# A recurrent kernel: input products moved ahead of the time loop, and TensorE's time steps written as a hardware loop

**Profiler page.** The page is one execution under the profiler, slowest core; times in us unless marked ns, Lnnn a source line. Parts: engine busy times, 40 slices in busy tenths (PEclk is TensorE's granted clock), DMA queues, the critical chain, the costliest instruction groups (busy, mean ns, idle before and its releaser), DMA issues.

```text
span 3897.7 us, 307384 instructions
## 1 busy us (share of the span) xinstructions
PE 3572.1 (92%) x127757; PEld 3388.6 (87%) x127757; DVE 3071.1 (79%) x19466; ACT 1730.2 (44%) x14974; POOL 2305.7 (59%) x8762
## 2 busy tenths in 40 slices
PE   3999989999999999999999999999999999999987
PEld 3999988899898988999988998899999999899963
DVE  7877877777787877877777787788877778777876
ACT  3444444444444444444444444444444444444443
POOL 0666656666666666666666666666666666666642
PEclk7999999999999999999999999999999999999998
DMA  4000000000000000000000000000000000000001
GB/s 163 5 5 5 5 5 5 5 5 5 5 6 5 5 5 5 5 5 5 5 5 5 5 5 5 5 5 5 6 5 5 5 5 5 5 5 5 6 4 43
DMA packets 9266, 39.61 MB, mean 10 GB/s; under 512 B 524, under 2 KB 568, under 8 KB 7736
## 3 DMA queue, kind: packets, MB, share of 16 engines
q1 hardware_dynamic: 7776, 19.92, 1.4%
q10 hardware_dynamic: 88, 0.02, 0.0%
HBM read 15.75 MB, written 4.19 MB: 5 GB/s over the span
## 4 chain that ended last, share of the span: by engine, by line
PE 67%; DVE 11%; issue 10%; ACT 7%; POOL 5%; DMA 1%; DVEq 0%; SPq 0%; ACTq 0%; POOLq 0%
PE psum L1115 34%; PE psum L1088 23%; PE psum L1073 9%; ACT tpart L514 3%; POOL term L401 2%; DVE psum L890 2%; POOL sums L405 2%; ACT tfull L516 2%; DVE gates L775 2%; DVE tpart L832 1%; PE psum L1220 1%; DVE gates L769 1%; ACT qhat L521 1%; DVE psum L878 1%; ACT rz L481 1%
## 5 line engine op out<-in xcount | busy, mean ns | idle before, releaser
L1115 PE MATMUL psum<-tpart,cpl 128*128 128x32 f16 x65536 | 2025.7, 176 | 99.6 <-issue 80.9
L1115 PEld LDWEIGHTS psum<-tpart,cpl 128*128 128x128 f16 x65536 | 1814.8, 96 | 170.0 <-issue 117.3
L1088 PE MATMUL psum<-hpart,whh 128*128 128x32 f16 x49344 | 1520.6, 176 | 72.7 <-issue 56.2
L1088 PEld LDWEIGHTS psum<-hpart,whh 128*128 128x128 f16 x49344 | 1372.2, 96 | 97.8 <-issue 83.8
L514 ACT ACTIVATE tpart<-psum 128x8 f16<-128x8 f32 x4096 | 703.7, 178 | 1179.8 <-DVE psum L890 1145.4
L890 DVE TENSOR_REDUCE psum<-psum 128x8 f32<-128x24 f32 x4096 | 726.2, 189 | 325.8 <-PE psum L1115 245.0
L832 DVE SCALAR_TENSOR_TENSOR tpart<-tfull,tpart 128x8 f16<-128x8 f32 x4098 | 717.1, 178 | 147.0 <-ACT tfull L516 11.6
L401 POOL TENSOR_TENSOR term<-coef,qhat 128x32 f32<-128x32 f32 (+1 forms) x1536 | 431.0, 281 | 552.4 <-ACT qhat L521 551.5
L516 ACT ACTIVATE tfull<-psum 128x8 f32<-128x8 f32 x4096 | 688.1, 175 | 0.0
L878 DVE SCALAR_TENSOR_TENSOR psum<-cub,sums 128x16 f32<-128x16 f32 x1536 | 309.6, 202 | 228.7 <-POOL sums L405 147.6
L405 POOL TENSOR_TENSOR sums<-sums,term 128x32 f32<-128x32 f32 (+1 forms) x1536 | 410.3, 267 | 120.3
(11 more groups left out here) (167 smaller groups left out, 3642.4 us busy)
## 6 DMA issues: line engine op xcount, KB each, us to landing
xrow<-in_x_dram SPq DMA_DIRECT2D x4, 1024.0 KB, 13.4
out_dram<-space SPq DMA_DIRECT2D x16, 256.0 KB, 2.0
space<-in_L_cond_W_hh_dram SPq DMA_DIRECT2D x1, 3072.0 KB, 10.5
wih<-in_L_cond_W_ih_dram SPq DMA_DIRECT2D x1, 3072.0 KB, 19.8
space<-in_L_cond_coupling_dram SPq DMA_DIRECT2D x1, 1024.0 KB, 12.6
xrow<-in_cond_dram SPq DMA_DIRECT2D x1, 1024.0 KB, 4.4
wih<-in_L_cond_Wk_dram SPq DMA_DIRECT2D x1, 1024.0 KB, 9.8
wih<-in_L_cond_Wo_dram SPq DMA_DIRECT2D x1, 1024.0 KB, 11.8
```

Source lines behind the costliest of these rows:

```text
L1088: mm = pe.matmul(gate_out[part][:, :, :, col:col + B], whh[:, w, k, n * P:(n + 1) * P], copies_in(hpart[:, k, :, :]), start=(col == 0 and ...
L1115: mm = pe.matmul(stage_out[a][:, :, :, col:col + B], cpl[:, w, k, n * P:(n + 1) * P], copies_in(tpart[:, s % 2, k, :, :]), start=(col == 0 ...
```

**Timings so far.**

| what | value |
|---|---|
| time, median of 3 runs | 3905.99 us |
| time of the profiled execution | 3899.93 us |
| its span | 3897.7 us |
| PE busy | 3572.1 us, 92%, 127757 instructions |
| DVE, ACT, POOL busy | 3071.1, 1730.2, 2305.7 us |
| mean granted TensorE clock | 0.984 |
| chain that ended last: PE, DVE, issue, ACT | 67%, 11%, 10%, 7% |
| instruction queue q8 | 998 packets, 16.35 MB |
| first stage products of the first step start | 91.7 us |
| last stage products of the last step end about | 3760 us |

**Reference program.**

```
# x: [B=4, T=512, D=512], cond: [4, 512]
def cell(h, x):                               # GRU, h starts as cond
    gi = x @ W_ih + b_ih                      # does not depend on h
    gh = h @ W_hh + b_hh
    r = sigmoid(i_r + h_r); z = sigmoid(i_z + h_z)
    n = tanh(i_n + r * h_n)
    return (1 - z) * n + z * h
x = x + scan(cell, cond, x)                   # 512 steps in sequence

def derivative(q, p, drive):
    i_couple = tanh(q) @ coupling.T
    dq = q - q**3 / 3 - p + drive + i_couple + bias
    dp = 0.08 * (q + 0.7 - 0.8 * p)
# 512 steps in sequence, four stages (Runge-Kutta) in each, q and p clipped
x = x + scan(rk4_step, (cond, cond), x)
x = x + attention_over_8_blocks(x)            # with a layer norm
x = x + linear_sampling(x, cond)
```

**Change tried.** The products `x @ W_ih` for all 512 steps are made before the first step, from fp32 operands, in four chunks of 128 steps with twelve groups of four matmuls (512 columns each); ScalarE adds the bias and stores them in SBUF. Loads and the turning of x go by chunks of steps instead of by batch rows, and coupling is turned between chunks. The work of splitting x and W_ih, and of summing input products in the loop, falls away on VectorE. GRU work for steps past the last is left out. On TensorE 510 of the 512 steps become a loop with two steps in its body, whose first instruction is placed at the start of an instruction block; the other engines stay written out.

```diff
-        xT_all = sb("xT", [P, T + UNROLL + 3, K, B])
+        xT_all = sb("xT", [P, T + 1, K, B])
         xT = xT_all[:, 1:T + 1, :, :]
-        space = sb("space", [P, 47 * D])
-
-        XC = UNROLL * B
-        xpart = sb("xpart", [P, 2, UNROLL * KB], fp16)
-        gisum = sb("gisum", [P, G3, XC])
-        gi = sb("gi", [P, G3, UNROLL, B])
+        space = sb("space", [P, 48 * D])
+        gi = space[:, :].rearrange("p (t n b) -> p t n b", n=G3, b=B)
...
+        gbank = [pscore] + pwork
...
+            load_x(0)
+            for j in range(3):
+                sp.dma_start(wih[:, :, j * D:(j + 1) * D],
+                             W_ih[:, j * D:(j + 1) * D].rearrange("(k p) n -> p k n", p=P)).then_inc(in_wih[j], 16)
             sp.dma_start(w_row, W_hh.rearrange("(k p) n -> p k n", p=P)).then_inc(in_whh, 16)
+            load_x(1)
...
+            def keep_inputs(i, tiles):
+
+                for n in tiles:
+                    g = i * G3 + n
+                    act.wait_ge(gi_mm, g + 1)
+                    act.activation(gi[:, i * P:(i + 1) * P, n, :], gbank[g % 4].rearrange("p (t b) -> p t b", b=B),
+                                   ACT.Identity, bias=bias3[:, 2, n:n + 1]).then_inc(gi_ready, 1)
...
+            for i in range(CHUNKS):
+                if i == CHUNKS - 1:
+                    act.wait_ge(whh_ready, 1)
+                keep_inputs(i, range(0, 2 * K))
+                if i + 1 < CHUNKS:
+                    turn_x(i + 1)
+                keep_inputs(i, range(2 * K, G3))
+                if i == 0:
+                    act.wait_ge(scales_ready, 1)
+                    for k in range(K):
+                        act.activation(whh[:, 0, k, :], w_row[:, k, :], ACT.Identity, scale=scale[:, 0:1]).then_inc(w_hi, 1)
...
-            split_x_high(1, UNROLL)
-            split_x_low(1, UNROLL)
-            dve.wait_ge(gi_mm[N], UNROLL)
-            for part in (RZ, N):
-                sum_inputs(part, UNROLL)
-                bias_inputs(part, UNROLL)
-
+            dve.wait_ge(gi_ready, GROUPS)
...
-                                         gi[:, 2 * K:3 * K, u, :],
+                                         gi[:, v - 1, 2 * K:3 * K, :],
...
-                    if u == 0 and s == 1:
-                        sum_inputs(N, at(2 * UNROLL))
-                    if u == UNROLL - 1 and s == 1:
-                        sum_inputs(RZ, at(3 * UNROLL))
...
+            def input_products(i, tiles):
+
+                for n in tiles:
+                    g = i * G3 + n
+                    if i == 0 and n % K == 0:
+                        pe.wait_ge(in_wih[n // K], 16)
+                    if n == 0:
+                        pe.wait_ge(xT_ready, B * (i + 1))
+                    if g >= 4:
+                        pe.wait_ge(gi_ready, g - 3)
+                    for k in range(K):
+                        mm = pe.matmul(gbank[g % 4], wih[:, k, n * P:(n + 1) * P], xT[:, i * P:(i + 1) * P, k, :],
+                                       start=(k == 0), stop=(k == K - 1))
+                    mm.then_inc(gi_mm, 1)
...
+            for i in range(CHUNKS):
+                input_products(i, range(0, 2 * K))
+                if i == 1:
+                    pe.wait_ge(in_c, 16)
+                    pe.wait_ge(xT_ready, 2 * B)
                     for k in range(K):
+                        for n in range(K):
+                            mm = pe.transpose(bounce[k][:, n * P:(n + 1) * P], c_row[:, n, k * P:(k + 1) * P], ident[:, :])
+                        mm.then_inc(cturned, 1)
+                    pe.wait_ge(cpl_ready, 1)
+                if i + 1 < CHUNKS:
+                    turn_x(i + 1)
+                input_products(i, range(2 * K, G3))
...
-            def step(at, u):
-                now, tail, gru = at(u + 1), at(u + 2), at(u + 3)
+            def step(now, gru):
                 for s in range(4):
 
                     pe.wait_ge(t_parts[s][0], now)
@@ -1129,21 +1045,17 @@
                     stage_products(s, k_second, range(HK)).then_inc(stage_mm[s][0], 1)
                     stage_products(s, k_first, range(HK + 1, K))
                     stage_products(s, k_second, range(HK, K)).then_inc(stage_mm[s][1], 1)
-                    if s == 0:
-                        pe.wait_ge(h_parts, gru)
-                    for c in GATES_AFTER[s]:
-                        gates_mm(c)
-                    if s == 3:
-
-                        if u == 0:
-                            pe.wait_ge(x_parts, at(3 * UNROLL))
-                        pe.wait_ge(z_sum, gru)
-                        input_products(range(u * G3 // UNROLL, (u + 1) * G3 // UNROLL))
-
-            for t in range(0, T, UNROLL):
-                at = counts(t)
-                for u in range(UNROLL):
-                    step(at, u)
+                    if gru is not None:
+                        if s == 0:
+                            pe.wait_ge(h_parts, gru)
+                        for c in GATES_AFTER[s]:
+                            gates_mm(c)
+
+            with nc.Fori(0, T - 2, 2, engines=bass.OrderedEngineSet([pe.engine]), head_slot={pe.engine: 0}) as t:
+                step(pe.snap(t + 1), pe.snap(t + 3))
+                step(pe.snap(t + 2), pe.snap(t + 4))
+            for t in range(T - 2, T):
+                step(t + 1, None)
```

More of the change, by code:

```diff
@@ L67 @@
 GATES_AFTER = [range(0, K), range(K, 2 * K), range(2 * K, G3), range(0)]
[L70 to L75, removed]
+CHUNKS = T // P
+GROUPS = CHUNKS * G3
 def build(nc, x, cond, W_ih, W_hh, b_ih, b_hh, coupling, fhn_bias, rms_w, Wk, Wo, ln_g, ln_b, out):
@@ L109, in build @@
         fbias = sb("fbias", [P, K])
[L110 to L114, removed]
+        amax = sb("amax", [P, 3])
+        amaxa = sb("amaxa", [P, 3])
+        pow2 = sb("pow2", [P, 3])
+        scale = sb("scale", [P, 3])
         sprod = sb("sprod", [P, 1])
@@ L190, in build @@
         bounce, pwork, pscore = banks[0:4], banks[5:8], banks[4]
[L191 to L197, removed]
+        gbank = [pscore] + pwork
+        w_row = space[:, 36 * D:36 * D + K * 3 * D].rearrange("p (k n) -> p k n", k=K)
         c_row = space[:, 24 * D:24 * D + K * D].rearrange("p (n k) -> p n k", n=K)
@@ L250, in build @@
         small_turned = sem("small_turned")
-        in_small, in_wih, in_whh, in_c = sem("in_small"), sem("in_wih"), sem("in_whh"), sem("in_c")
+        in_small, in_whh, in_c = sem("in_small"), sem("in_whh"), sem("in_c")
+        in_wih = [sem(f"in_wih{i}") for i in range(3)]
         in_x = [sem(f"in_x{i}") for i in range(2)]
@@ L257, in build @@
         cturned = sem("cturned")
[L259 to L262, removed]
+        gi_mm, gi_ready = sem("gi_mm"), sem("gi_ready")
+        scales_ready, w_hi = sem("scales_ready"), sem("w_hi")
         whh_ready = sem("whh_ready")
@@ L305, in _, with load_x @@
         def _(sp):
-            def load_x(b):
-                sp.dma_start(xrow[:, b % 2, :, :], x[b].rearrange("(n p) d -> p n d", p=P)).then_inc(in_x[b % 2], 16)
+            def load_x(i):
+                sp.dma_start(xrow[:, i % 2, :, :], x[:, i * P:(i + 1) * P, :].rearrange("b p d -> p b d")).then_inc(in_x[i % 2], 16)
+            load_x(0)
+            for j in range(3):
+                sp.dma_start(wih[:, :, j * D:(j + 1) * D],
+                             W_ih[:, j * D:(j + 1) * D].rearrange("(k p) n -> p k n", p=P)).then_inc(in_wih[j], 16)
             sp.dma_start(w_row, W_hh.rearrange("(k p) n -> p k n", p=P)).then_inc(in_whh, 16)
+            load_x(1)
             sp.dma_start(c_row, coupling.rearrange("(n p) k -> p n k", p=P)).then_inc(in_c, 16)
[L311 to L319, removed]
+            for i in range(2, CHUNKS):
+                sp.wait_ge(turned, B * (i - 1))
+                load_x(i)
+            sp.wait_ge(turned, B * CHUNKS)
             sp.dma_start(grid.rearrange("p b d -> p (b d)"),
@@ L323, in _ @@
                 sp.dma_start(dst, src.unsqueeze(0).broadcast_to([P, D])).then_inc(in_rows, 16)
-            sp.wait_ge(wih_ready, 1)
+            sp.wait_ge(gi_mm, GROUPS)
             sp.dma_start(wk_row, Wk.rearrange("(n p) d -> p n d", p=P)).then_inc(in_mats, 16)
@@ L346, in _ @@
             pool.memset(ones[:, :], 1.0)
-            pool.memset(xT_all[:, T + 1:T + UNROLL + 3, :, :], 0.0)
             pool.memset(x1keep[:, :], 0.0)
[L350 to L353, removed]
+            pool.wait_ge(amax_ready, 3)
+            pool.partition_all_reduce(amaxa[:, :], amax[:, :], P, bass.bass_isa.ReduceOp.max).then_inc(amax_all, 1)
             pool.wait_ge(phat_ready, 1)
@@ L383, in _, with step @@
             start_sums(1)
-            def step(at, u):
-                now, tail = at(u + 1), at(u + 2)
+            def step(t):
+                now, tail = t + 1, t + 2
                 pool.wait_ge(q1_ready, now)
@@ L411, in step @@
                         pool.wait_ge(x1keep_ready, now)
-                        next_drive(tail, now)
-                start_sums(tail)
```

(156 more changed lines are left out.)

11 lines of the change are left out of this document (3 added, 8 removed).

**After the run.** Faster: a run takes 1.6% less time than it did.

| | before | after |
|---|---|---|
| median, same chip | 3903.99 us | 3839.98 us (3838.92 to 3840.98) |
| ratio, 95% interval | | 0.984 (0.9823 to 0.9858) |
| profiled span | 3897.7 us | 3836.9 us |
| first stage products start | 91.7 us | 208.1 us |
| loop ends (last stage products) | 3760.4 us | 3699.5 us |

What follows compares the result with a forecast made beforehand. TensorE was taken to pace the time loop, closely followed by the round trip through VectorE and ScalarE. From 3906 us, minus 159 for the steps, plus 128 ahead, minus 4 at the end gave 3871 us, range 3830 to 4080.

Steps and rivals of the forecast that it cites:

- the gain of the steps: Time loop: a step falls from 7.17 to 6.86 us, over 512 steps 159 us gained.
- the loop would end the issue gaps: TensorE's time loop: most of the "issue" idle time, 80.9 us before stage products alone, goes if the body is at hand.
- a little relief of VectorE: Time loop: less VectorE work may bring a step without an issue gap from 6.94 to 6.86 us.
- the 4 for gate products left out at the end: Last two steps: dropping unused gate products gains 4 us.
- taking 24 products, 402 us of TensorE's busy time, out of the fourth window: Fourth stage window of each step: almost no gain, as the sum, tanh and split take 0.76 us there.
- The work ahead of the first step: Before the loop: the first step starts near 220 us instead of 92, 128 us lost.
- The price of a matmul: Before the first step: 192 fp32 products of 512 columns at 0.86 us each at full clock, 165 us.
- what comes beside these matmuls: Before the first step: with transposes, coupling matrix and first loads, the products end near 207 us.
- The strongest way to a slower time: TensorE's loop: each branch back waits 1 us beyond the free window, 255 times, about 4125 us; chance of slower overall 0.42.

**Why the prediction was right on the time and wrong on its cause.**

The main cause of the gain: once the input products had left the step, TensorE had a pause of 0.68 us in each step, and the gaps of its instruction stream vanished. Before the change it had 142 us of idle time that nothing but "issue" explained; after it, under 1 us; with the steps written out again, 4.6 us, and the same 3840.4 us. With the pause filled by 24 products that nobody reads and the steps written out, 157.6 us of gaps came back and the kernel took 4016.2 us. With the same products and the loop it took 3786.5 us. So a pause or a loop ends the gaps; this change has both and needed one.

Why the pause is enough, though 902 packets of instructions still come in, the traces make likely and do not show. In the kernel with the full stream written out, 92% of TensorE's gaps of over 0.15 us ended 1.2 to 1.6 us after an instruction packet had landed. While the steps ran, both kernels with gaps took in one packet every 3.70 us; the written-out steps with the pause needed one only every 3.91 us, while a loop of the full 248 products runs at a pace that would ask for one every 3.48 us. The products' going lowered the number of instructions and made the pause at once, and no run parts the two.

- The prediction was 3871 us, with a range of 3830 to 4080; measured were 3840, a gain of 64 us where 35 were forecast. The way and the range held, the latter near its lower end. That the sum came out so near is in part luck: it had the gain of the steps right in size and gave it to the wrong part of the change.
- It said the loop would end the issue gaps, if its body is at hand at each branch, and that this with a little relief of VectorE would give 159 us. This step failed in its cause. The gaps did end, and the body is held (13 packets instead of 998), but with the loop alone undone the time was the same. The steps gave 177 us, near the 159 and the 4 for gate products left out at the end. The nearness hides two sizes that were off and partly cancel: the gaps cost more than their idle time, 230 us between the full stream written out and looped, and the lower clock, left out of the sum, took 51 to 54 us back.
- It said that taking 24 products, 402 us of TensorE's busy time, out of the fourth window would give almost nothing, because there the sum, tanh and split take 0.76 us whatever TensorE does. As to the length of that way this held: it was 0.76 us after the change too, and 24 products put back beside the loop cost nothing. But the conclusion missed what the empty place does to the instruction stream: with the steps written out, putting them back cost 4016.2 - 3840.4 = 176 us.
- The work ahead of the first step was put at 128 us and measured 116. The price of a matmul, 0.86 us, was exact (165.6 us for 192). It came from 0.98 us at a granted clock of 0.87; that clock is the mean of the last 98 us before the change and does not stand in the row that was named for it. The term that was too large is what comes beside these matmuls, transposes, coupling matrix and first loads: 42 us, measured 27, the products ending at 192 us and not at 207.
- A change of the clock was not in the sum. The granted clock in the loop fell from about 1.00 to 0.82, a step at the lower clock takes 6.85 us against 6.69, and filling the pause brought back the clock and 54 us. So the change gave away 51 of the 228 us that its steps would have gained at the full clock, between a fifth and a quarter.
- The strongest way to a slower time, 1 us of waiting beyond the free window at each branch back, did not happen for a body of two steps, wherever its head stood in a block (3842.3 us with the head in mid-block). It happened threefold for a body of four steps in the kernel before: 3.3 us a turn, 4306.8 us.

The sum that was measured, in spans: +116.4 us ahead, -177.3 us in the steps, +0.1 us behind them. In times, and with the kernel before at 3918.7 us on another chip, the parts are estimated as 118 us ahead, 20 us gained by VectorE's relief, 230 us gained by the ended gaps and 54 us lost to the clock; together 78 us gained, from 3918.7 to 3840. The 20 us are what is left over, so that this sum closes proves nothing about them.

**What to carry to other kernels.**

Where the costliest engine's idle time is "issue" in a long written-out stream of very short instructions, look first at whether it ever pauses: here a held loop or a small pause in each step ended such gaps, and the loop with no pause was the fastest, as it kept the clock. Taking work off an engine in a place where it would wait anyway can still pay, by such a side effect, and can cost, by a lower TensorE clock; test both by putting back idle work of the same size. Before turning a stream into a loop, count the instructions of the body: two steps with 992 loads and matmuls were held, four with 1984 were not and cost 3.3 us a turn.

The work ahead of the loop bought little here. A loop of two steps with 248 products in each ran its steps in 3440.5 us. With the 91.7 us ahead and the 137.3 us behind of the kernel before, and the 20 us of VectorE's input work, that makes an estimated 3690 us for a short loop with the input products left where they were, 150 us less than the change. It was not built, and the input products would have to be laid out so that they repeat every two steps.

**What the runs showed of the hardware that was not expected.**

- Gaps for "issue" in TensorE's written-out stream depend on how full it is. With 224 products and a pause of 0.68 us in a step of about 6.85 us there were 4.6 us in the whole kernel, with 248 products and no pause 142 to 158 us of idle time; a gap was 0.4 us long on average, the longest 1.0. With 248 products the stream came in at one packet of 16.4 KB every 3.70 us, before the change as with the extra products. The Trainium skill, "Runtime: NRT & Kernel Launch", section "Instruction fetch mechanics", says that crossing a block of instructions is mostly hidden; here that held only with the pause.
- A loop on TensorE with 992 loads and matmuls in its body made 14 instruction packets in the whole kernel and no idle time at the branch, one with 1984 made nine a turn and 3.3 us idle at each branch back.
- With a pause of 0.68 us in 6.85 us the granted clock was 0.82 on average, with single steps at 1.00 and others at 0.75; with the pause filled it was 1.00. A group of fp16 products of 32 columns that ran wholly at 0.50, so at 1.2 GHz (2017.60 to 2018.45 after the change), started one every 0.853 / 32 = 26.7 ns, a like group at 1.00 one every 0.805 / 32 = 25.2 ns: at half the array clock such short products lose only 6%. The Trainium skill, "TensorE: Matmul & The Clock Gate", Part 1, says that the clock follows how busy the array has been; the trace agrees.
- The kernel before differed between chips and calls, 3904, 3937 and 3919 us. The kernels with the pause differed less: 3840.0 us where the kernel before took 3904, and 3840.4 and 3842.3 us where it took 3937.
